# Own key stores ahead of late loads, and first maxima on 128 padded rows, in a three-attention block on eight cores

## The chip, the cores and the metric

The kernel runs on all eight cores of one Trainium2 chip. Each core computes 128 of the 1024 token rows and needs nothing from the others. The metric is the device time in microseconds of the slowest core, as the median of three executions; lower is better.

## What is computed

One block of a transformer: self attention over the 1024 tokens, cross attention over 6404 context rows, an MLP, and a second attention over the same 6404 context rows after an adaptive layer norm. There are 16 heads of 8 columns. Cut to what matters:

```python
m = silu(mod) @ ada_w + ada_b                       # six shifts, scales and gates
h = layer_norm(x) * (1 + scale_msa) + shift_msa
q, k, v = split(h @ qkv_w + qkv_b, 3)
x = x + (mha(q, k, v) @ self_o_w + self_o_b) * gate_msa          # 1024 keys
q = layer_norm(x, g, b) @ q_w + q_b
k, v = split(context @ kv_w + kv_b, 2)
x = x + mha(q, k, v) @ cross_o_w + cross_o_b                     # 6404 keys
x = x + mlp(layer_norm(x) * (1 + scale_mlp) + shift_mlp) * gate_mlp
xq, xkv = ada_ln(x, cond), ada_ln(context, cond)
return x + mha(xq @ Wq + bq, xkv @ Wkv + bkv) @ Wp + bp          # 6404 keys
```

## The kernel before

There are three attentions in a row: `own` (1024 keys), `cross` and `last` (6404 keys each). Heads are worked in eight pairs. Keys come in chunks of 512; a chunk is projected by TensorE, ScalarE brings it out twice (`kf` in fp32 at L529, its bf16 first part `kp` at L537), and VectorE or GpSimd splits the rest into two more bf16 parts (L728 to L730, or L480 to L484), so that three bf16 parts stand for one fp32 key. The parts go to DRAM (L373 for own and last on the queue of SyncE, SP; L492 for cross on GpSimd's queue) and come back with the heads of a pair in rows: `load_pair` (L390) puts the two heads of a pair into one of four ring buffers `keys`, head 0 in rows 3 to 50 and head 1 in rows 67 to 114. Rows 0 to 2 and 64 to 66 hold ones (L358); with them a product subtracts the maximum of a query.

For each pair the kernel first finds the maximum of every query's scores: TensorE multiplies the queries of one head with 512 keys (L996, 51 of 128 rows), VectorE reduces it from PSUM (L763). When a pair is done, its negated maxima are cut into three bf16 parts (L782 to L789), turned by TensorE (L979) and written into the ones' rows of the queries. Then come the batches: per batch four tiles of 128 keys, eight products of scores (L1012, both heads), one exponential of 1024 columns on ScalarE (L580), and four products with the values (L1028, 17 columns each). The maxima of pair p+1 run between the batches of pair p. Cross and last have 13 batches a pair; in the ramp, the first eight batches of pair 0, three maxima stand in each batch, later two.

Seven chunks of cross keys are projected ahead of `own` (EARLY), the other six beside its batches. `kp` has six slots, so the seventh chunk that is written (the fifth of cross) waits until the first own chunk is stored. The order on every engine is written out in the program; the SP queue issues in order and a wait holds back all that stands behind it. The context for the cross projections, `ctx_t`, is loaded in four pieces (L344); pieces 2 and 3 serve chunks 5 to 8 and 9 to 12. `w` is loaded in three pieces, the last (L399) from block `q` on. `values_out` of the first cross chunk on ScalarE (L549) waits for `ones_and_zeros(CROSS)` of GpSimd (L325 to L330). `queries_in` (L569) brings the placed queries out of PSUM.

Of the kernel before, what the change touches and what calls it, by code (L numbers as in the profile page):

```python
# [25 lines left out]
ACT = mybir.ActivationFunctionType  # L26
AX_X = mybir.AxisListType.X
F32 = mybir.dt.float32
BF16 = mybir.dt.bfloat16

CORES = 8
P = 128
# [7 lines left out]
CTX_TILES = -(-CTX // P)  # L40
SCALE = float(DH) ** -0.5
PARTS = 3
# [18 lines left out]
HEAD_AT = 4  # L61

# [83 lines left out]
def block_program(nc, a, out):  # L146
# [52 lines left out]
    with ExitStack() as ctx:  # L199
        def sb(name, shape, dt=F32):  # L200
            return ctx.enter_context(nc.sbuf_tensor(name, shape, dt))
# [3 lines left out]
        def sem(name):  # L205
            if name not in sems:
                sems[name] = ctx.enter_context(nc.semaphore(name))
            return sems[name]
# [6 lines left out]
        queries = {at.name: sb(f"{at.name}_queries", [P, PAIRS, P], BF16) for at in ATT}  # L215
        values = {at.name: sb(f"{at.name}_values", [P, at.tiles, PAIRS, VW]) for at in ATT}
# [43 lines left out]
        def weight(name, k=0):  # L260
            return w[:, W_AT[name] + k, :]
# [52 lines left out]
        def rows_of(half):  # L314

            return slice(HALF * half, HALF * half + ROWS_USED)

        def place_of(p):

            return (M_BANK if p in PLACED[0] else X_BANK if p in PLACED[1] else O_BANK), p % (PAIRS // 2)  # L320
# [15 lines left out]
        def _(sp):  # L336
# [5 lines left out]
            def load_ctx_t(k):  # L342
                r = slice(CHUNK * CTX_LOADS[k], min(CHUNK * CTX_LOADS[k + 1], CTX))
                sp.dma_start(ctx_t[:, r], a["ctx_t"][:, r]).then_inc(sem(f"ctx_t_loaded{k}"), 16)  # L344
# [11 lines left out]
            for r in ring:  # L356
                for half in range(2):
                    sp.dma_start(r[HALF * half:HALF * half + PARTS, :].bitcast(F32), a["ones"]).then_inc(sem("ones_loaded"), 16)  # L358
            for k in range(2, len(CTX_LOADS) - 1):
                load_ctx_t(k)  # L360

# [37 lines left out]
            sp.dma_start(w[:, W_EARLY:, :], a["w"][:, W_EARLY:, :]).then_inc(sem("w_loaded"), 16)  # L399
            for c in chunks["own"]:  # L400
                store_keys(c)

            wait_keys(OWN)
            for p in range(SLOTS):
                load_pair(OWN, p)
# [30 lines left out]
        def _(pool):  # L436
# [33 lines left out]
            ones_and_zeros(pool, OWN, 4)  # L470
            ones_and_zeros(pool, CROSS, 4)
# [42 lines left out]
        def _(act):  # L514
# [50 lines left out]
            def queries_in(at):  # L565
                for n, pairs in enumerate(PLACED):
                    act.wait_ge(sem(f"{at.name}_q_rows"), n + 1)
                    bank, k = place_of(pairs[0])
                    nc.scalar.activation(queries[at.name][:, pairs[0]:pairs[-1] + 1, :],  # L569
                                         ps[:, bank, k * P:(k + len(pairs)) * P].rearrange("r (p q) -> r p q", q=P),  # L570
                                         ACT.Copy).then_inc(sem(f"{at.name}_q_placed"), 1)
# [60 lines left out]
            token_queries(CROSS)  # L632
            queries_in(CROSS)
# [276 lines left out]
        def _(pe):  # L910
# [59 lines left out]
            def event(at, e):  # L970
# [23 lines left out]
                for k, c in enumerate(chunks):  # L994
                    c0, width = c * CHUNK, at.chunk_width(c)
                    last = nc.tensor.matmul(ps[:, bank + k, 0:width], queries[at.name][rows_of(half), p, :],  # L996
                                            ring[n % SLOTS][rows_of(half), at.ring_at + c0:at.ring_at + c0 + width],
                                            start=True, stop=True)
# [44 lines left out]
            def attend(at):  # L1043
# [51 lines left out]
                pe.wait_ge(sem(f"{at.name}_heads_t"), 1)  # L1095
                nc.tensor.matmul(ps[:, X_BANK, P:2 * P], heads_t[:, :], weight(OUT[at.name][1]), start=True, stop=True
# [38 lines left out]
            pe.wait_ge(sem("w_loaded"), 16)  # L1135
# [68 lines left out]
```

## Time and profile before

| | us |
|---|---|
| median of three runs | 522.56 (522.02 to 526.02) |
| the profiled execution, its own time | 529.05 |
| span of its slowest core (core 5) | 527.2 |
| spans of the eight cores | 514.6 to 527.2 |
| busy: TensorE / VectorE / ScalarE / GpSimd | 439.7 / 378.7 / 301.3 / 86.0 |
| chain that ended last: TensorE / VectorE / DMA | 54% / 25% / 11% |

The median and the profiled execution are different executions of the same kernel. The profile counts from the first instruction of a core; 1.85 us of the profiled time lie outside the span. The first 53 us are projections and loads, `own` runs to about 111 us, `cross` from about 123 to 331, the MLP to about 345, `last` to the end. TensorE's granted clock is printed as a share of full speed: 1.00 is 2.4 GHz, 0.50 is 1.2 GHz.

### The profile page before, as it was taken

The numbers are of one execution on the slowest core, as the hardware profiler recorded it, in microseconds if no ns is written. First come the engines' busy times: TensorE is split into PE (matmuls) and PEld (weight loads), VectorE is DVE, ScalarE is ACT, GpSimd is POOL, SyncE is SP. The second block draws the span as 40 slices with busy tenths as digits, with TensorE's granted clock in tenths as the row PEclk, the third lists the DMA queues.
The fourth block names the chain that finished last, engine by engine and source line by source line (L and its number), as shares of the span: only waits on it lengthen the run. The fifth ranks groups of instructions, "written<-read, shape, count | busy, mean of one in ns | idle before, by whom it ended". The sixth has DMA issues, their size and how long they took to land.

```text
span 527.2 us, 11190 instructions; the slowest of 8 cores (514.6 to 527.2 us)
## 1 busy us (share of the span) xinstructions
PE 439.7 (83%) x4550; PEld 207.6 (39%) x4550; DVE 378.7 (72%) x905; ACT 301.3 (57%) x377; POOL 86.0 (16%) x111
## 2 busy tenths in 40 slices
PE   5962399736889999999999989566899999999975
PEld 4641144312423444444544443321334444444432
DVE  4554678644977998899999960258769999999910
ACT  1733056611333767677777679320337777677685
POOL 3211045520400221133222221000000000000000
PEclk8895579965855999999999999755559999999999
DMA  7985725993200716454411002991006415600000
GB/s 197 283 201 101 101 61 114 161 191 81 82 15 1 115 52 143 96 101 94 103 52 42 31 31 53 152 168 18 2 1 95 77 33 82 96 2 1 2 1 6
DMA packets 16683, 42.69 MB, mean 81 GB/s; under 512 B 3756, under 2 KB 10032, under 8 KB 14944
## 3 DMA queue, kind: packets, MB, share of 16 engines
q1 hardware_dynamic: 15224, 37.06, 35.7%
q0 software_dynamic: 1408, 4.92, 4.3%
q8 instruction: 36, 0.59, 0.5%
q14 instruction: 15, 0.12, 0.1%
HBM read 31.28 MB, written 10.69 MB: 80 GB/s over the span
## 4 chain that ended last, share of the span: by engine, by line
PE 54%; DVE 25%; DMA 11%; issue 4%; ACT 3%; SPq 1%; POOL 0%; POOLq 0%; ACTq 0%; DVEq 0%
PE ps L1028 19%; DVE max_part L763 17%; PE ps L996 16%; PE ps L1012 9%; DMA own_k_parts<-kp 4%; PE ps L935 4%; DMA cross_k_parts<-kp 3%; ACT probs L580 2%; PE ps L945 2%; DMA keys<-own_k_parts 2%; PE ps L917 2%; DVE xh L692 2%; DMA w<-in_w 2%; SPq L390 1%; PE ps L1039 1%
## 5 line engine op out<-in xcount | busy, mean ns | idle before, releaser
L763 DVE TENSOR_REDUCE max_part<-ps 128x1 f32<-128x512 f32 (+2 forms) x422 | 280.1, 697 | 54.6 <-PE ps L996 50.8
L580 ACT ACTIVATE probs<-ps 128x1024 f32<-128x1024 f32 (+1 forms) x224 | 224.4, 1009 | 127.2 <-PE ps L1012 124.7
L996 PE MATMUL ps<-keys,cross_queries 51*128 51x512 bf16 (+1 forms) x208 | 79.6, 419 | 14.1 <-DVE max_part L763 7.2
L996 PE MATMUL ps<-keys,last_queries 51*128 51x512 bf16 (+1 forms) x208 | 83.0, 438 | 7.5 <-DVE max_part L763 6.6
L1028 PE MATMUL ps<-probs,last_values 128*17 128x256 f32 x816 | 69.4, 408 | 2.2 <-ACT probs L580 1.5
L1028 PE MATMUL ps<-probs,cross_values 128*17 128x256 f32 x816 | 69.6, 408 | 1.6 <-ACT probs L580 1.5
L1012 PE MATMUL ps<-last_queries,keys 51*128 51x128 bf16 x816 | 61.4, 228 | 0.5 <-DVE last_queries L757 0.5
L1012 PE MATMUL ps<-cross_queries,keys 51*128 51x128 bf16 x816 | 61.1, 227 | 0.0
L996 PEld LDWEIGHTS ps<-keys,cross_queries 51*128 51x128 bf16 x208 | 18.6, 95 | 75.4 <-DVE max_part L763 49.5
L1012 PEld LDWEIGHTS ps<-last_queries,keys 51*128 51x128 bf16 x816 | 40.6, 98 | 10.1 <-issue 7.6
L1012 PEld LDWEIGHTS ps<-cross_queries,keys 51*128 51x128 bf16 x816 | 40.5, 98 | 10.0 <-issue 7.3
L996 PEld LDWEIGHTS ps<-keys,last_queries 51*128 51x128 bf16 x208 | 18.7, 96 | 64.6 <-DVE max_part L763 57.5
L462 POOL TENSOR_TENSOR rstd<-mv,minus_half 128x4 f32<-128x4 f32 (+2 forms) x19 | 17.2, 908 | 130.7 <-DVE mv L683 130.7
L480 POOL TENSOR_TENSOR kr<-kf,kp 128x512 f32<-128x512 f32 (+1 forms) x19 | 21.0, 1105 | 92.2 <-ACT kp L537 92.2
L797 DVE TENSOR_REDUCE num<-ps 128x16 f32<-128x64 f32 x24 | 4.2, 214 | 42.7 <-PE ps L1039 42.7
L529 ACT ACTIVATE kf<-ps,cols 128x512 f32<-128x512 f32 (+1 forms) x28 | 18.9, 674 | 18.1 <-PE ps L935 17.8
L537 ACT ACTIVATE kp<-ps,cols 128x512 bf16<-128x512 f32 (+1 forms) x28 | 18.7, 668 | 10.5 <-DMA own_k_parts<-kp 10.5
L692 DVE TENSOR_SCALAR xh<-nat,mv,rstd 128x128 f32<-128x128 f32 (+1 forms) x59 | 24.5, 437 | 0.1
L1028 PEld LDWEIGHTS ps<-probs,last_values 128*17 128x17 f32 x816 | 14.0, 97 | 24.5 <-issue 17.1
L1028 PEld LDWEIGHTS ps<-probs,cross_values 128*17 128x17 f32 x816 | 14.2, 97 | 23.8 <-issue 14.6
L935 PE MATMUL ps<-last_values,w 128*128 128x512 f32 (+1 forms) x26 | 15.5, 682 | 8.9 <-ACT kp L537 8.8
L996 PE MATMUL ps<-keys,own_queries 51*128 51x512 bf16 x32 | 13.0, 468 | 11.8 <-DMA keys<-own_k_parts 8.9
(125 smaller groups left out, 401.6 us busy)
## 6 DMA issues: line engine op xcount, KB each, us to landing
keys<-last_k_parts SPq DMA_DIRECT2D x48, 200.1 KB, 8.2
keys<-cross_k_parts SPq DMA_DIRECT2D x24, 200.1 KB, 7.6
cross_k_parts<-kp POOLq DMA_DIRECT2D x12, 384.0 KB, 9.8
last_k_parts<-kp SPq DMA_DIRECT2D x12, 384.0 KB, 4.1
keys<-cross_k_parts SPq DMA_DIRECT2D x24, 160.0 KB, 12.7
nat<-in_ctx SPq DMA_DIRECT2D x12, 256.0 KB, 3.3
keys<-own_k_parts SPq DMA_DIRECT2D x48, 32.0 KB, 3.6
last_values<-in_ctx_t SPq DMA_DIRECT2D x1, 1024.0 KB, 16.1
```

Source lines behind the costliest of these rows:

```text
L462: nc.gpsimd.tensor_tensor(rstd[:, slot, 0:tiles], mv[:, slot, 0:tiles, 1], minus_half[:, 0:tiles], ALU.pow).then_inc(sem("roots"), 1)
L480: nc.gpsimd.tensor_tensor(kr[:, i, r], kf[:, i, r], parts(0), ALU.subtract).then_inc(sem("pool_split"), 1)
L529: nc.scalar.activation(kf[:, c.index % 2, 0:c.rows], ps[:, banks(c)[1], 0:c.rows], ACT.Identity, bias=KEYS[c.at.name][1])
L537: nc.scalar.activation(kp[:, c.index % STORES, SLOT_OF[0], 0:c.rows], ps[:, banks(c)[1], 0:c.rows], ACT.Identity, bias=KEYS[c.at.name][1]) ...
L580: nc.scalar.activation(probs[:, g % 2, :, 0:n, :].rearrange("p s t q -> p s (t q)"), src, ACT.Exp, scale=SCALE).then_inc(sem(f"{at.name}_e ...
L692: return nc.vector.tensor_scalar(target, source, mv[0:r, slot, t, 0:1], rstd[0:r, slot, t:t + 1], ALU.subtract, ALU.mult)
L763: nc.vector.tensor_reduce(max_part[:, p % 2, half, k:k + 1], src.rearrange("p b n -> p (b n)"), AX_X, ALU.max).then_inc(sem(f"{at.name}_ma ...
L917: last = nc.tensor.transpose(ps[:, banks(c)[0], t * P:t * P + r], xh[0:r, c.index % 2, t, :], ident[0:r, 0:r])
L935: nc.tensor.matmul(ps[:, banks(c)[1], 0:c.rows], KEYS[c.at.name][0], source(c)[:, 0:c.rows], start=True, stop=True).then_inc(sem("keyed"), 1)
L996: last = nc.tensor.matmul(ps[:, bank + k, 0:width], queries[at.name][rows_of(half), p, :], ring[n % SLOTS][rows_of(half), at.ring_at + c0: ...
L1012: last = nc.tensor.matmul(ps[:, S_BANK + 2 * (g % 2) + half, n * P:(n + 1) * P], keys[rows_of(half), at.ring_at + t * P:at.ring_at + (t + ...
L1028: last = nc.tensor.matmul(ps[32 * n:32 * n + VW, O_BANK, 0:2 * P], values[at.name][:, t, p, :], probs[:, g % 2, :, n, :], start=(t < TILES ...
```

## The change

Three edits that touch each other.

**The SP queue.** The two own key stores are issued right behind the early loads. The ones, the pieces 2 and 3 of `ctx_t` and the late part of `w`, which stood ahead of them, come behind, in part between the loads of the own pairs. The ones now wait until GpSimd has cleared the rings. TensorE's wait for the late weights moves from the start of `own` to its output product.

```diff
-            for r in ring:
-                for half in range(2):
-                    sp.dma_start(r[HALF * half:HALF * half + PARTS, :].bitcast(F32), a["ones"]).then_inc(sem("ones_loaded"), 16)
-            for k in range(2, len(CTX_LOADS) - 1):
-                load_ctx_t(k)
...
-            sp.dma_start(w[:, W_EARLY:, :], a["w"][:, W_EARLY:, :]).then_inc(sem("w_loaded"), 16)
             for c in chunks["own"]:
                 store_keys(c)
-
+            load_ctx_t(2)
+            sp.wait_ge(sem("rows_cleared"), 1 + SLOTS * PIECES)
+            for r in ring:
+                for half in range(2):
+                    sp.dma_start(r[HALF * half:HALF * half + PARTS, :].bitcast(F32), a["ones"]).then_inc(sem("ones_loaded"), 16)
             wait_keys(OWN)
-            for p in range(SLOTS):
+            load_pair(OWN, 0)
+            load_ctx_t(3)
+            load_pair(OWN, 1)
+            sp.dma_start(w[:, W_EARLY:, :], a["w"][:, W_EARLY:, :]).then_inc(sem("w_loaded"), 16)
+            for p in range(2, SLOTS):
                 load_pair(OWN, p)
...
+                if at is OWN:
+
+                    pe.wait_ge(sem("w_loaded"), 16)
                 nc.tensor.matmul(ps[:, X_BANK, P:2 * P], heads_t[:, :], weight(OUT[at.name][1]), start=True, stop=True
...
             pe.wait_ge(sem("mods_ready"), 3)
-            pe.wait_ge(sem("w_loaded"), 16)
```

**GpSimd** clears the four rings in 32 pieces and the padded queries, ahead of the ones and zeros of the cross values.

```diff
             ones_and_zeros(pool, OWN, 4)
+            nc.gpsimd.memset(padded[:, :, :].bitcast(F32), 0.0).then_inc(sem("rows_cleared"), 1)
+            wide_cols = CTX_TILES * P // PIECES
+            for r in ring:
+                for k in range(PIECES):
+                    nc.gpsimd.memset(r[:, k * wide_cols:(k + 1) * wide_cols].bitcast(F32), 0.0
+                                     ).then_inc(sem("rows_cleared"), 1)
             ones_and_zeros(pool, CROSS, 4)
```

**The maxima of pairs 0 and 1** of cross and last multiply all 128 rows. The queries of each head have a copy of their own in `padded_queries` with zeros in the other head's 64 rows; ScalarE makes it with four more copies of 64 rows per attention. From pair 2 on the maxima are as before, and those of `own` are untouched.

```diff
+PIECES = 8
+PADDED = 2
...
+        padded = sb("padded_queries", [P, PADDED, 2 * P], BF16)
...
+                    for p in pairs if at is not OWN else []:
+                        for half in range(2 if p < PADDED else 0):
+                            rows, k1 = slice(HALF * half, HALF * (half + 1)), place_of(p)[1]
+                            nc.scalar.activation(padded[rows, p, half * P:(half + 1) * P],
+                                                 ps[rows, bank, k1 * P:(k1 + 1) * P], ACT.Copy)
...
+            act.wait_ge(sem("rows_cleared"), 1)
             queries_in(CROSS)
...
-                    last = nc.tensor.matmul(ps[:, bank + k, 0:width], queries[at.name][rows_of(half), p, :],
-                                            ring[n % SLOTS][rows_of(half), at.ring_at + c0:at.ring_at + c0 + width],
+                    rows, q = rows_of(half), queries[at.name][rows_of(half), p, :]
+                    if at is not OWN and p < PADDED:
+                        rows, q = slice(0, P), padded[:, p, half * P:(half + 1) * P]
+                    last = nc.tensor.matmul(ps[:, bank + k, 0:width], q,
+                                            ring[n % SLOTS][rows, at.ring_at + c0:at.ring_at + c0 + width],
```

On the queue of SP, from the early loads to the own pairs, the rows stand so before (`last_values<-in_ctx_t` is a piece of `ctx_t`, `own_k_parts<-kp` the own stores, `keys<-own_k_parts` six loads a pair):

```order
L355 DMA wide<-in_rows 128x768
L358 DMA keys<-in_ones 3x3264 x8
L344 DMA last_values<-in_ctx_t 128x2048
L344 DMA last_values<-in_ctx_t 128x1796
L399 DMA w<-in_w 128x1920
L373 DMA own_k_parts<-kp 128x3x512 [waits keys_split] x2
L390 DMA keys<-own_k_parts 16x1024 [waits own_keys_stored1,own_keys_stored0]
L390 DMA keys<-own_k_parts 16x1024 x23
```

And now:

```order
L358 DMA wide<-in_rows 128x768
L370 DMA own_k_parts<-kp 128x3x512 [waits keys_split] x2
L347 DMA last_values<-in_ctx_t 128x2048
L402 DMA keys<-in_ones 3x3264 [waits rows_cleared]
L402 DMA keys<-in_ones 3x3264 x7
L387 DMA keys<-own_k_parts 16x1024 [waits own_keys_stored1,own_keys_stored0]
L387 DMA keys<-own_k_parts 16x1024 x5
L347 DMA last_values<-in_ctx_t 128x1796
L387 DMA keys<-own_k_parts 16x1024 x6
L407 DMA w<-in_w 128x1920
L387 DMA keys<-own_k_parts 16x1024 x12
```

The own stores have moved ahead of eleven issues, and the ones stand behind a new wait.

On GpSimd, behind the last root of the own statistics, now:

```order
L333 MEMSET own_values 128x64 [waits own_q_normed]
L475 MEMSET padded_queries 128x256
L479 MEMSET keys 128x408 x32
L328 MEMSET cross_values 128x136
L330 MEMSET cross_values 4x8 [waits pool]
L333 MEMSET cross_values 128x400
L502 DMA cross_k_parts<-kp 128x3x512 [waits keys_split] x7
```

Before, the rows for `padded_queries` and `keys` were not there, so 33 fills now stand ahead of the three on `cross_values` and of the seven cross stores.

On TensorE, one batch in the ramp of cross, before:

```order
L996 MATMUL ps<-keys,cross_queries 128x512 [waits cross_max_free]
L1012 MATMUL ps<-cross_queries,keys 128x128 [waits cross_exps]
L1012 MATMUL ps<-cross_queries,keys 128x128 x7
L996 MATMUL ps<-keys,cross_queries 128x512 [waits cross_max_free] x2
L1028 MATMUL ps<-probs,cross_values 17x256 [waits cross_exps]
L1028 MATMUL ps<-probs,cross_values 17x256 x3
```

And the same batch now:

```order
L1015 MATMUL ps<-keys,padded_queries 128x512 [waits cross_max_free]
L1031 MATMUL ps<-cross_queries,keys 128x128 [waits cross_exps]
L1031 MATMUL ps<-cross_queries,keys 128x128 x7
L1015 MATMUL ps<-keys,padded_queries 128x512 [waits cross_max_free] x2
L1047 MATMUL ps<-probs,cross_values 17x256 [waits cross_exps]
L1047 MATMUL ps<-probs,cross_values 17x256 x3
```

The order is the same; only the maxima read the padded queries and all rows of the ring.

## Rows read from the trace of the kernel before

**Rows 1.** The page, granted TensorE clock in 40 slices of the span, in tenths.

```profile
PEclk8895579965855999999999999755559999999999
```

**Rows 2.** DMA issues: out<-in, queue, count, KB each, median us to landing.

```profile
last_k_parts<-kp SPq DMA_DIRECT2D x12, 384.0 KB, 4.1
...
own_k_parts<-kp SPq DMA_DIRECT2D x2, 384.0 KB, 23.2
```

**Rows 3.** Timeline of the SP queue: start us, us, line, transfer, count.

```profile
8.24 3.60 SPq L358 DMA_DIRECT2D keys<-in_ones  x8
...
19.51 2.17 SPq L373 DMA_DIRECT2D own_k_parts<-kp  x2
44.83 11.75 SPq L390 DMA_DIRECT2D keys<-own_k_parts  x24
```

**Rows 4.** Timeline of ScalarE: start us, us, operation, in brackets the idle time before.

```profile
22.75 0.60 ACT L549 ACTIVATE cross_values<-ps 128x512 f32<-128x512 f32 x1
23.23 1.19 ACT L569 ACTIVATE own_queries<-ps 128x128 bf16<-128x128 f32 x3
...
42.40 0.69 ACT L537 ACTIVATE kp<-ps,cols 128x512 bf16<-128x512 f32 x1 [9.93 <-DMA own_k_parts<-kp]
...
116.81 0.28 ACT L569 ACTIVATE cross_queries<-ps 128x128 bf16<-128x128 f32 x1 [1.57 <-PE ps L966]
```

**Rows 5.** GpSimd's instructions by shape: count, busy us, mean ns.

```profile
L449 POOL MEMSET place<- 128x1536 f32 x1 | 1.4, 1377 | 0.1
...
L437 POOL MEMSET ident<- 128x128 f32 x1 | 0.2, 204 | 0.3 <-POOLq L1198 0.3
```

**Rows 6.** Timeline of GpSimd, where the fills of the cross values begin and end.

```profile
14.87 0.24 POOL L325 MEMSET cross_values<- 128x136 f32 x1
...
15.21 0.80 POOL L330 MEMSET cross_values<- 128x400 f32 x1
```

**Rows 7.** Timeline of VectorE: splits of early chunks, first reductions of own.

```profile
29.58 0.69 DVE L728 TENSOR_TENSOR kr<-kf,kp 128x512 f32<-128x512 f32 x1 [1.66 <-ACT kp L537]
...
31.38 0.15 DVE L861 TENSOR_TENSOR shifts<-ps,cols 128x1 f32<-128x1 f32 x1
...
33.14 0.69 DVE L728 TENSOR_TENSOR kr<-kf,kp 128x512 f32<-128x512 f32 x1
...
54.20 2.36 DVE L763 TENSOR_REDUCE max_part<-ps 128x1 f32<-128x1024 f32 x2 [4.82 <-PE ps L996]
...
61.30 2.68 DVE L763 TENSOR_REDUCE max_part<-ps 128x1 f32<-128x512 f32 x4 [2.85 <-PE ps L996]
```

**Rows 8.** The chain that ended last, to 130 us: start us, us, what.

```profile
104.57 13.85 DMA cross_k_parts<-kp
```

**Rows 9.** Stretches: us, busy us (count) of PE, PEld, DVE, ACT, POOL, clock, DMA, GB/s.

```profile
145.70:165.90 20.20, 18.05 (x135) 6.32 (x134) 15.17 (x32) 7.04 (x8) 1.02 (x1) 0.50 0.00 1
165.90:170.80 4.90, 4.90 (x47) 1.74 (x46) 3.96 (x13) 2.30 (x3) 0.00 (x0) 0.51 0.01 3
178.00:184.00 6.00, 5.93 (x76) 3.34 (x72) 5.82 (x12) 4.57 (x5) 2.93 (x3) 1.00 0.78 102
...
356.40:363.40 7.00, 6.19 (x12) 0.77 (x12) 7.00 (x7) 0.00 (x0) 0.00 (x0) 0.50 0.12 20
370.40:390.50 20.10, 17.95 (x134) 6.31 (x133) 13.67 (x22) 6.71 (x7) 0.00 (x0) 0.50 0.01 2
```

**Rows 10.** The same view in the MLP, where TensorE works on 128 rows.

```profile
336.00:340.00 4.00, 2.93 (x11) 2.34 (x11) 0.50 (x3) 1.26 (x5) 0.00 (x0) 0.50 1.01 154
340.00:344.00 4.00, 1.61 (x8) 1.40 (x7) 1.48 (x6) 0.35 (x2) 0.55 (x1) 0.83 1.03 160
```

**Rows 11.** Timeline of TensorE in the ramps, at half clock: start us, us, operation, count.

```profile
148.09 0.61 PE L996 MATMUL ps<-keys,cross_queries 51*128 51x512 bf16 x1 [0.27 <-DVE max_part L763]
148.63 1.05 PE L1028 MATMUL ps<-probs,cross_values 128*17 128x256 f32 x8
...
367.44 0.61 PE L1012 MATMUL ps<-last_queries,keys 51*128 51x128 bf16 x8 [0.55 <-DVE last_queries L757]
```

## The prediction, made blind

> **What bounds the kernel now.** I read the granted clock of the page first, then the timelines of the first 60 us, then the stretches at which the clock is low. In [rows 1] the reader is to see two valleys at tenths 5 and 6 beside the start: around slices 10 to 12 (132 to 171 us, the beginning of cross) and 25 to 29 (330 to 395 us, MLP and the beginning of last). TensorE ran there at 1.2 GHz, elsewhere mostly at 2.4.
>
> The start is bound by a DMA queue. The two own stores are issued at 19.5 us [rows 3] but take 23.2 us to land, where stores of the same size take 4.1 us elsewhere [rows 2]: pieces 2 and 3 of the context and the late weights were issued just ahead. Two things wait for them. ScalarE stands 9.93 us, to 42.40, because the fifth cross chunk needs a slot of `kp` [rows 4], and SP begins with the own pairs only at 44.83 [rows 3]. So the first reduction of an own maximum starts at 54.20, after 4.82 us of waiting, and pair 1 adds another wait of 2.85 us at 61.30 [rows 7].
>
> The ramps of cross and last are bound by TensorE at half clock. From 145.7 to 165.9 us, seven batches, the clock is 0.50, and VectorE, with three reductions a batch, is busy 15.17 of 20.20 us; in last it is 13.67 of 20.10 [rows 9]. At full clock, later in cross, VectorE is busy 5.82 of 6.00 us [rows 9]: it is then the bound.
>
> **The start, step by step.** GpSimd's clears begin where the fills of the cross values began, at 14.87 [rows 6]. A piece has 408 columns of fp32. Fills of 128 and 1536 columns take 204 and 1377 ns [rows 5], so a column costs (1377 - 204) / 1408 = 0.833 ns and a piece 204 + 280 x 0.833 = 437 ns; without the part that does not grow with columns it is 340 ns. Thirty-two are 10.9 to 14.0 us. I take 12.5 with the padded queries, so they end at 27.4. The upper bound is the fill of 400 strided columns, 0.80 us [rows 6]: 25.6 us, to 40.5. The fills of the cross values follow (14.87 to 16.01 in [rows 6], 1.14 us), so `cross_ones` is ready at 28.5 instead of 16.0.
>
> Queued behind it on ScalarE is `values_out` of the first cross chunk, which began at 22.75 and now waits 5.8 us. Behind it stand the own queries and all further chunks: 0.60 + 1.19 us [rows 4], then two copies of chunk 1, each of 0.69 [rows 4], so chunk 1 can be split at 28.5 + 0.60 + 1.19 + 1.38 = 31.7. A split takes VectorE 31.38 - 29.58 = 1.80 us, and once 33.14 - 31.38 = 1.76 us of modulation stand between [rows 7]. Six splits and that make 12.6 us: VectorE is free for maxima at 44.3. Copies of ScalarE (three a chunk, under 2 us) lie beside this. I find no second reason to wait there: stores issued at 19.5 land by 26 at the 4 to 6 us of a queue that holds no late loads, long before the slot is wanted at about 37.
>
> SP stands at its new wait until 27.4, then issues eight ones (3.60 us) and the six loads of pair 0 (11.75 / 24 = 0.49 each, 2.9 us) [rows 3]: 33.9, landing some 4 us later at 38, ahead of 44.3. Pair 1 is issued by 37.4 after one piece of context and lands behind its 0.9 MB, in the low forties; it is wanted near 50. Piece 2 of the context, for the chunks from the sixth on, is issued at 22 instead of 12 and has about 15 us; piece 3 and the late weights serve work past 60 us. These moves cost nothing as long as that work starts no earlier; without cover each would cost its landing, some 4 us.
>
> So the first reduction moves from 54.20 to 44.3, which is 9.9 us, and of the 2.85 us for pair 1 I count 2.5. I take 0.9 off for handshakes between engines: **11.5 us**. Bounds: with clears to 40.5 everything shifts 13.1 us and the gain is about -0.6, nothing; with 10.9 us of clears and an own stage that begins at full clock it is perhaps 14. Behind own, the last cross store takes 13.85 us to land [rows 8], and cross waits for it. That delay is one of loads issued in the same stage and it moves with them, so I carry the 11.5 us to the end.
>
> **The ramps.** The padded maxima do the same 512 columns. Their price is that a 128-row product cannot run beside the scores of the other half, as a 51-row one can; their possible return is the clock. In which places did the clock rise? After 2.93 busy of 4 us with 128-row products in the MLP (0.50 in 336 to 340, 0.83 in the next 4 us) [rows 10]; and at the end of the ramp, after 4.90 us in which TensorE had no idle time [rows 9]. It did not rise in 356.4 to 363.4 with 51-row maxima and 6.19 of 7 us busy, nor in 20 us of ramp with 18.05 busy [rows 9]. Padded maxima are 128-row work, and as they no longer overlap the scores, a batch at half clock leaves TensorE little or no idle time. Both resemble the places with a rise, so I expect one in the first few us of each ramp if not before. Which of the two matters the trace does not settle.
>
> At full clock the ramp goes at VectorE's pace. That returns at most its idle time: 20.20 - 15.17 = 5.0 us plus 0.9 us in 165.9 to 170.8 for cross, 20.10 - 13.67 = 6.4 plus as much for last, 13.3 together [rows 9]. If the clock rises only after 4.9 us, as it did there, I lose that share of the idle, 1.2 + 1.6 us: **10.5 us**. The maxima of pair 0 ahead of the ramp return nothing: VectorE is busy 7.00 of 7.00 us there [rows 9].
>
> The four small copies cost 0.28 us each by the nearest row [rows 4]. In cross they lie behind the loads of the keys. In last two stand ahead of the first maxima: **-0.6 us**; the other two come behind the start of pair 0 and are hidden.
>
> The sum: 529.05 - 11.5 - 10.5 + 0.6 = 507.65 for the profiled execution. It is 1.2% above the median of its runs, 522.56, so I scale: 507.65 / 529.05 x 522.56 = 501.4, and say **501 us**.
>
> The Trainium skill, in TensorEngine Tiling, section Key Properties, says that changing the tiling mode drains TensorE. By that rule the padded maxima speak against this change, as each batch now alternates between whole-array maxima, 64-row scores and narrow value products. The trace has no row with such a change between maxima and scores; a drain at each is the third rival below.
>
> **The rivals.** *Everything lifts the clock early*: the padded maxima of pair 0 raise it before the ramp (13.3 instead of 10.5), and the start gains 14. Then 529.05 - 14 - 13.3 + 0.6 = 502.4, or 496. For it speaks that in pair 0 every busy microsecond is now a 128-row one, against it that TensorE still waits for VectorE there. Chance 0.15.
>
> *The clears gate the start*: at the price of strided fills the start gives nothing. 529.05 + 0.6 + 0.6 - 10.5 = 519.75, or 513. Against it speak the contiguous fills [rows 5]. Chance 0.12.
>
> *The padding only costs, on the other side of zero*: the clock stays at 0.50, and every product drains before the next shape. Standing alone, a maximum takes 0.61 us, eight scores 0.61, the value products 1.05 [rows 11]: 3 x 0.61 + 0.61 + 1.05 = 3.49 us for a batch with three maxima, where seven now take 20.20, 2.89 each; with two maxima 2.88, where 4.90 us hold 2.5, 1.96 each. Seven times 0.60 and five times 0.92 are 8.8 us an attention, 17.6 for two. Then 529.05 - 11.5 + 0.6 + 17.6 = 535.8, or 529, slower by 1.3%. At no drain at all the overlap costs nothing, since TensorE had 2.15 us idle in the seven batches. It decides from about 5.5 us an attention on, where the gain of the start is used up; at half of 8.8 it is 527, or 520.5. That the clock never rises speaks against [rows 9] and [rows 10]. Chance 0.13, of it 0.04 slower by over 1%, 0.07 within, 0.02 faster.
>
> **How the numbers follow.** The forecast has 0.60, its own range 495 to 507. The range for 8 in 10 takes the early clock and the gating clears in: 494 to 513. What 1% is, 5.2 us, is about what a measurement of this kernel can tell from no change. Faster by over 1% (under 517.3): 0.60 + 0.15 + 0.12 + 0.02 = 0.89. Within 1%: 0.07. Slower: 0.04.
>
> **What would show it.** In the profile after, the own stores land in 4 to 6 us, ScalarE's long wait is a shorter one for GpSimd near 23 to 29 us, the clears take 12 us with about 0.4 us a piece, and the first own reduction starts near 44. The granted clock in the ramps is 1.00 within 5 us, VectorE is busy nearly all of the ramp, and a batch with three maxima takes 2.1 to 2.3 us. I am wrong if the clears run past 33 us, if a late piece of the context holds TensorE, if the clock is 0.50 through the ramps, or if what own gains is waited for again before the first maxima of cross.

## The result and the profile after

| | before | after |
|---|---|---|
| median of four runs each, same chip | 523.12 us (522.02 to 526.02) | 512.38 us (510.58 to 514.85) |
| the profiled execution, its own time | 529.05 us | 514.07 us |
| spans of the eight cores | 514.6 to 527.2 us | 502.3 to 512.2 us |
| granted clock, mean of a core | 0.851 to 0.873 | 0.914 to 0.929 |

The ratio is **0.976, 95% interval 0.972 to 0.980**: faster by 2.4%. That is 11 us above the forecast 501, outside its own range of 495 to 507 and 0.6 us inside the wide range of 494 to 513. The ramps gained by the forecast mechanism, and more than forecast. The start gained at its first reduction as forecast, but almost nothing of that lasted. In some executions of these kernels the cores of one die run at a lower granted clock and the time is some per cent longer; every ratio here leaves such executions out, and the rows of e6, whose trace is of one, are of a core with the usual clock.

The page of after, against [rows 1]: both valleys are gone but for a few slices.

```profile
span 512.2 us, 11224 instructions; the slowest of 8 cores (502.3 to 512.2 us)
PEclk9868589976889999999999999668799999999988
```

**The start on core 5**, the core of the rows ahead of the prediction. First the queue of SP, against [rows 3] (start, us, line, transfer, count):

```profile
19.28 2.17 SPq L370 DMA_DIRECT2D own_k_parts<-kp  x2
...
27.92 3.18 SPq L402 DMA_DIRECT2D keys<-in_ones  x8
31.22 2.80 SPq L387 DMA_DIRECT2D keys<-own_k_parts  x6
...
37.85 0.46 SPq L407 DMA_DIRECT2D w<-in_w  x1
38.35 5.92 SPq L387 DMA_DIRECT2D keys<-own_k_parts  x12
```

The DMA issues of the same core, against [rows 2] (KB each, median us to landing):

```profile
w<-in_w SPq DMA_DIRECT2D x1, 960.0 KB, 14.5
...
own_k_parts<-kp SPq DMA_DIRECT2D x2, 384.0 KB, 3.4
```

GpSimd's clears and ScalarE's wait behind them, against [rows 6] and [rows 4]:

```profile
14.77 13.12 POOL L479 MEMSET keys<- 128x408 f32 x32
...
28.14 0.80 POOL L333 MEMSET cross_values<- 128x400 f32 x1
```

```profile
29.03 0.60 ACT L559 ACTIVATE cross_values<-ps 128x512 f32<-128x512 f32 x1 [6.80 <-POOL cross_values L333]
```

VectorE's first own reductions, against [rows 7], and TensorE's first maximum of pair 2:

```profile
45.28 2.35 DVE L779 TENSOR_REDUCE max_part<-ps 128x1 f32<-128x1024 f32 x2
...
49.61 2.69 DVE L779 TENSOR_REDUCE max_part<-ps 128x1 f32<-128x512 f32 x4
...
58.95 2.08 DVE L779 TENSOR_REDUCE max_part<-ps 128x1 f32<-128x512 f32 x3 [5.66 <-PE ps L1015]
```

```profile
58.33 0.58 PE L1015 MATMUL ps<-keys,own_queries 51*128 51x512 bf16 x1 [6.76 <-issue]
```

The stores land in 3.4 us instead of 23.2. Pair 0 starts at 45.28, 8.9 us earlier than in [rows 7]; pair 1 at 49.61, 11.7 us earlier, and without the wait of 2.85 us in brackets. Then the new stall: the loads of pairs 2 and 3 are issued from 38.35 on, behind piece 3 of the context and 960 KB of late weights, which themselves take 14.5 us to land, to 52.4. The last of the six loads of pair 2 lands at 58.24. TensorE gets its first maximum of pair 2 only at 58.33, after 6.76 us without work; the scores of pair 0 stand behind that maximum in its order, and VectorE stands 5.66 us. The first three stretches show that the DMA engines were full from 44 to 56 us, while TensorE had little to do and in the last 4 us nothing (us, busy us (count) of PE, PEld, DVE, ACT, POOL, clock, DMA, GB/s):

```profile
44.00:48.00 4.00, 0.43 (x3) 0.00 (x0) 3.90 (x6) 0.00 (x0) 1.18 (x2) 0.50 1.01 272
48.00:52.00 4.00, 2.61 (x6) 0.51 (x6) 3.26 (x10) 0.00 (x0) 0.00 (x0) 0.50 1.05 230
52.00:56.00 4.00, 0.00 (x0) 0.00 (x0) 1.12 (x6) 0.00 (x0) 0.00 (x0) 0.50 1.05 158
...
136.00:156.00 20.00, 18.56 (x195) 6.38 (x187) 18.73 (x46) 10.16 (x10) 1.02 (x1) 0.94 0.01 2
...
350.00:360.00 10.00, 8.97 (x60) 2.83 (x60) 5.78 (x10) 3.37 (x4) 0.00 (x0) 0.51 0.01 2
360.00:375.00 15.00, 14.28 (x159) 5.09 (x158) 14.00 (x28) 8.53 (x9) 0.00 (x0) 0.99 0.00 1
```

**The ramps** are the last three lines, against [rows 9]. In 20 us of the ramp of cross TensorE now does 195 products instead of 135, at clock 0.94 instead of 0.50, and VectorE is busy 18.73 us instead of 15.17: it has become the bound. In last the first 10 us still go at 0.51, the rest at 0.99.

**The slowest core** is another one now, core 6, and it shows something that the prediction does not have. Its VectorE, GpSimd and SP:

```profile
16.42 9.76 DVE L745 CAST kp<-kr 128x512 bf16<-128x512 f32 x1
26.21 0.69 DVE L746 TENSOR_TENSOR kp<-kr,kp 128x512 bf16<-128x512 f32 x1
```

```profile
13.51 12.23 POOL L479 MEMSET keys<- 128x408 f32 x32
```

```profile
26.93 2.16 SPq L370 DMA_DIRECT2D own_k_parts<-kp  x2
```

A cast of the own split, 0.64 us on core 5, lasts 9.76 us here: to 26.18, half a microsecond after the 32 clears end at 25.74. The own stores wait for it and start 7.7 us later than on core 5.

**Where 15 us went.** I took the same events in both traces and their medians over the eight cores (gain: median of the eight differences, which is not always the difference of the two medians):

| event (start, us) | before | after | gain |
|---|---|---|---|
| own stores issued | 18.6 | 18.5 | 0.1 |
| first reduction of own | 49.6 | 44.6 | 4.9 |
| second pair of own: maxima written into the queries | 63.5 | 62.8 | -0.1 |
| heads of own done | 103.4 | 102.5 | 0.4 |
| first reduction of cross | 116.7 | 115.5 | 1.5 |
| pair 0 of cross: maxima written (ramp begins) | 136.5 | 132.9 | 3.5 |
| pair 1 of cross: maxima written (ramp over) | 166.5 | 156.7 | 9.3 |
| first reduction of last | 343.4 | 334.2 | 8.3 |
| pair 0 of last: maxima written | 361.1 | 350.5 | 9.8 |
| pair 1 of last: maxima written | 391.2 | 375.3 | 15.5 |
| end | 521.0 | 505.5 | 15.0 |

The start's gain of 4.9 us is given back by the second own pair. The ramps return 9.3 - 3.5 = 5.8 us in cross and 15.5 - 9.8 = 5.7 in last, the maxima of pair 0 ahead of them 2.0 and 1.5, together 15.0. The 1.5 us by which the first reduction of cross comes earlier are lost again, 1.0 between the ramp of cross and `last`, 0.5 behind the ramp of last. These 15.0 us are between two profiled executions; between the medians of four it is 10.7, as the profiled execution of before lies 5.9 us above its median and that of after 1.7. What differs in the executions without a trace is not known.

### The profile page after: what moved, and what is told of

Same layout as the page of the kernel before. It is cut to its first block, busy times and chain, and to the rows that moved or that the text cites. A ratio compares the mean times of both kernels' runs of the same rounds, so it can differ in the third digit from the quotient of the medians.

```text
span 512.2 us, 11224 instructions; the slowest of 8 cores (502.3 to 512.2 us)
## 1 busy us (share of the span) xinstructions
PE 422.5 (82%) x4541; PEld 201.9 (39%) x4550; DVE 385.6 (75%) x905; ACT 303.8 (59%) x385; POOL 98.7 (19%) x144
## 4 chain that ended last, share of the span: by engine, by line
PE 50%; DVE 31%; DMA 8%; issue 5%; ACT 4%; SPq 2%; POOL 0%; POOLq 0%; ACTq 0%
DVE max_part L779 19%; PE ps L1047 17%; PE ps L1015 14%; PE ps L1031 9%; PE ps L951 4%; DMA keys<-own_k_parts 3%; ACT probs L595 3%; DMA cross_k_parts<-kp 2%; DVE xh L708 2%; DVE kp L745 2%; PE ps L961 2%; SPq L387 2%; PE ps L933 2%; DVE stats L686 1%; DVE max_parts L798 1%
## 5 line engine op out<-in xcount | busy, mean ns | idle before, releaser
L1047 PE MATMUL ps<-probs,cross_values 128*17 128x256 f32 x816 | 65.7, 387 | 1.6 <-ACT probs L595 1.5
L1015 PE MATMUL ps<-keys,cross_queries 51*128 51x512 bf16 (+1 forms) x156 | 56.8, 378 | 4.0 <-DVE max_part L779 3.2
L1015 PE MATMUL ps<-keys,last_queries 51*128 51x512 bf16 (+1 forms) x156 | 56.8, 378 | 1.4 <-DVE max_part L779 1.3
L1031 PE MATMUL ps<-last_queries,keys 51*128 51x128 bf16 x816 | 56.5, 223 | 1.5 <-issue 0.7
L1031 PE MATMUL ps<-cross_queries,keys 51*128 51x128 bf16 x816 | 55.9, 220 | 1.0 <-DVE max_part L779 0.5
L1015 PE MATMUL ps<-keys,padded_queries 128*128 128x512 bf16 (+1 forms) x95 | 36.4, 438 | 15.4 <-DVE max_part L779 8.3
L1031 PEld LDWEIGHTS ps<-cross_queries,keys 51*128 51x128 bf16 x816 | 36.7, 95 | 11.4 <-issue 8.9
L1015 PEld LDWEIGHTS ps<-keys,cross_queries 51*128 51x128 bf16 x156 | 14.4, 92 | 50.1 <-DVE max_part L779 30.6
L1015 PEld LDWEIGHTS ps<-keys,last_queries 51*128 51x128 bf16 x156 | 14.4, 93 | 39.9 <-DVE max_part L779 33.0
L1015 PEld LDWEIGHTS ps<-keys,padded_queries 128*128 128x128 bf16 x104 | 9.2, 102 | 41.1 <-DVE max_part L779 31.6
```

What stands on the lines that cost most here:

```text
L1015: last = nc.tensor.matmul(ps[:, bank + k, 0:width], q, ring[n % SLOTS][rows, at.ring_at + c0:at.ring_at + c0 + width], start=True, stop=True)
L1031: last = nc.tensor.matmul(ps[:, S_BANK + 2 * (g % 2) + half, n * P:(n + 1) * P], keys[rows_of(half), at.ring_at + t * P:at.ring_at + (t + ...
L1047: last = nc.tensor.matmul(ps[32 * n:32 * n + VW, O_BANK, 0:2 * P], values[at.name][:, t, p, :], probs[:, g % 2, :, n, :], start=(t < TILES ...
```

## The experiments

Each ratio is against runs of the kernel before, measured beside it on the same chip. The changed kernel, e1 to e4, e5 to e8, and e9 with e10 are four such groups; the last two have the same chip number on record, at different times. Every kernel computes the whole block.

### e1: all own pairs ahead of the late loads

```diff
-            load_pair(OWN, 0)
+            for p in range(SLOTS):
+                load_pair(OWN, p)
             load_ctx_t(3)
-            load_pair(OWN, 1)
             sp.dma_start(w[:, W_EARLY:, :], a["w"][:, W_EARLY:, :]).then_inc(sem("w_loaded"), 16)
-            for p in range(2, SLOTS):
-                load_pair(OWN, p)
```

> The changed kernel with one edit: all four own pairs are issued ahead of piece 3 of the context and of the late weights. Theory A (what own gained at its first reduction is lost again because pairs 1 and 2 land behind the late loads): from the first to the second turn of own it takes about 9 us again instead of some 14, and the time falls by 4 to 5 us, to about 508. Theory B (the loads of the pairs are slow because all transfers of 36 to 60 us share the DMA engines, the cross stores above all, whatever their order): the second turn stays where it is and the time stays at 512.

Measured: **506.77 us, ratio 0.963 (0.957 to 0.968)**. VectorE of core 5, the three lines that stand above for after:

```profile
44.17 2.35 DVE L777 TENSOR_REDUCE max_part<-ps 128x1 f32<-128x1024 f32 x2
...
48.51 2.70 DVE L777 TENSOR_REDUCE max_part<-ps 128x1 f32<-128x512 f32 x4
...
52.12 2.08 DVE L777 TENSOR_REDUCE max_part<-ps 128x1 f32<-128x512 f32 x3
```

Pair 2 follows pair 0 after 7.95 us instead of 13.67, and the 5.66 us in brackets are gone. In the medians over the cores the first two own pairs are 7.7 us apart instead of some 14, own is done at 97.5 instead of 102.5, and the end comes at 502.2 instead of 505.5. Only the order of the loads differs, so the stall at 52 us came from the late loads ahead of pairs 2 and 3. The edit moves the pairs ahead of piece 3 of the context and of the weights at once, so how the stall divides between these two is not shown. Of the 5.0 us gained in own 1.7 are lost again before the end; where was not tried.

### e2: the change without the padding

```diff
-                        for half in range(2 if p < PADDED else 0):
+                        for half in range(0):
...
-                    if at is not OWN and p < PADDED:
+                    if False:
```

The clears and the new order of the queue stay; the maxima are the 51-row ones of before and the small copies are gone.

> The changed kernel with the maxima of pairs 0 and 1 on 51 rows as before and without the four copies; the queue order and the clears stay. Theory A (the queue part returns nothing by the end of own, the padding returns all): the clock is 0.50 in both ramps again and the time is 523 to 527, no better than the kernel before. Theory B (the ramps gain because the work arrives earlier or because PE meets them warmer, not by the rows): clock and time stay near 512.

Measured: **ratio 1.003 (0.998 to 1.009)**: the start by itself brings nothing that can be measured. Stretches of core 5, ahead of the ramp of cross (the second line is a part of the first), in it, and in last:

```profile
114.00:132.00 18.00, 17.32 (x64) 7.33 (x62) 13.36 (x12) 4.50 (x7) 2.91 (x3) 0.50 0.33 89
...
119.00:129.00 10.00, 10.00 (x38) 4.72 (x35) 6.28 (x6) 3.24 (x5) 2.91 (x3) 0.50 0.28 76
...
140.00:160.00 20.00, 17.84 (x134) 6.29 (x133) 14.97 (x32) 6.83 (x8) 1.02 (x1) 0.50 0.01 2
340.00:364.00 24.00, 16.37 (x72) 5.07 (x71) 18.43 (x27) 4.65 (x7) 0.00 (x0) 0.50 0.72 97
```

The ramps are as before, 0.50 and 134 products in 20 us, and the cores end at 520.4 in the median instead of 505.5 in after. So, as far as that interval can tell, the padding is the whole gain of the change. The first two lines bear on a question that the prediction left open, whether 128-row work or the absence of idle time goes with the rise. TensorE is busy 17.32 of 18.00 us here, for 10 us of them without a pause, and the clock stays at 0.50: on this core the absence of idle time did not bring the rise. That 128-row work brings it does not follow, as 128-row projections stand among the 51-row maxima of this stretch too. (On the other seven cores of this run the stretch has a mean clock of 0.66 to 0.78.)

### e3 and e4: the fills of the cross values ahead of the clears

The idea was to end ScalarE's wait of 6.80 us by moving three short fills ahead of the clears: e3 is the changed kernel with that, e4 is e1 with that.

```diff
             ones_and_zeros(pool, OWN, 4)
+            ones_and_zeros(pool, CROSS, 4)
             nc.gpsimd.memset(padded[:, :, :].bitcast(F32), 0.0).then_inc(sem("rows_cleared"), 1)
...
-            ones_and_zeros(pool, CROSS, 4)
```

> The changed kernel with the fills of the cross values ahead of the 33 clears on GpSimd. Theory A: ScalarE no longer waits 6.8 us for them and the first own reduction moves from 44.6 to about 39 us (then the keys bound it: ones behind the clears, one pair, a landing), but pair 2 still lands near 58, so the time stays within 2 us of 512. Theory B (ScalarE's stall is what holds own): the time falls by the 5 to 6 us, to about 506.

> Both edits: fills of the cross values first, all own pairs ahead of the late loads. Theory A: the two gains add only here, first own reduction near 39 us, second turn of own near 48 to 52 us instead of 63, time 500 to 504. Theory B (one of the two is not a bound): no better than the better of the two alone.

Measured: **e3 0.993 (0.989 to 0.997), e4 0.978 (0.971 to 0.985)**, each worse than its parent (0.976 on its chip, and 0.963 on this one). Core 5 of e3, VectorE, GpSimd and SP:

```profile
16.97 10.16 DVE L745 CAST kp<-kr 128x512 bf16<-128x512 f32 x1
27.17 0.69 DVE L746 TENSOR_TENSOR kp<-kr,kp 128x512 bf16<-128x512 f32 x1
```

```profile
14.82 12.04 POOL L480 MEMSET keys<- 128x408 f32 x32
```

```profile
27.89 2.17 SPq L370 DMA_DIRECT2D own_k_parts<-kp  x2
```

What core 6 showed in after is here on all eight cores, and in e4 on seven: the first cast of the own split starts some 2 us after the clears have begun and ends 0.3 us after the last of them, 10.2 to 10.5 us later. The own stores start at 27 to 30 us and the first own reduction is at 51.8 in the median, against 44.6. ScalarE's wait for the fills did end, but on core 5 ScalarE stands 7.93 us for VectorE instead, and what the clears held up cost more.

The one free core of e4, core 0, shows that even there the wait was only the first of two. VectorE and TensorE of that core:

```profile
39.99 0.69 DVE L744 TENSOR_TENSOR kp<-kr,kp 128x512 bf16<-128x512 f32 x1
49.59 2.36 DVE L777 TENSOR_REDUCE max_part<-ps 128x1 f32<-128x1024 f32 x2 [8.90 <-PE ps L1013]
```

```profile
48.54 1.04 PE L1013 MATMUL ps<-keys,own_queries 51*128 51x512 bf16 x4 [13.08 <-DMA keys<-own_k_parts]
```

Its splits are done at 40.7, where the forecast for after had 44.3, but pair 0 lands only at 48.5: SP's wait for the clears lasts to 28.5, the loads go out from 31.5 on, and the stretches show the DMA engines full from 36 to 48 us (share 1.02 to 1.10); the cross stores, issued from 28.4 on by GpSimd, are in flight then too. Earlier splits alone return nothing here; the loads have to come earlier too, which is what e8 does.

### e5: the changed kernel again

> The changed kernel itself, beside the next three. Theory A (the first own split sometimes finds GpSimd's clears holding its memory port, as on one core of eight in the first profile, and then waits for the last of them, some 10 us): most cores store their own keys near 18 us, a core that is caught near 27, and the time is 508 to 516 as the number of caught cores falls. Theory B (core 6 was slow for another reason): no core has a cast of more than 1 us in the first split.

Measured: **0.971 (0.964 to 0.977)**. No core is held here, the first casts take 0.45 to 0.77 us, and the spans are 505.1 to 509.8 us. Core 1, GpSimd and VectorE:

```profile
13.43 13.13 POOL L479 MEMSET keys<- 128x408 f32 x32
```

```profile
16.34 0.47 DVE L745 CAST kp<-kr 128x512 bf16<-128x512 f32 x1
```

The cast begins 2.91 us into the clears, just as on core 6 of after (16.42 - 13.51), and slips through in 0.47 us. The clears then take 13.13 us; where the cast is held they take 12.0 to 12.2. The start of the cast to a hundredth of a microsecond does not decide it; what does stays open. In the traces of the six kernels whose clears stand where the changed kernel has them (after, e1, e2, e5, e6 and e7) core 6 of after is the only one of 48 cores that is held; there the cast begins 2.8 to 3.2 us into the clears, in e3 and e4, with 15 of 16 held, 1.9 to 2.2. Core 6 was the slowest in all four runs of after, in two of them by 1.1 us or less; whether its cast was held in the three without a trace is not known. With no held core in its trace the kernel has 0.971, with one 0.976, and the intervals overlap: a held core explains little of the 11 us that the forecast missed.

### e6 and e7: padding on one pair only

Both start from e1. e6 pads pair 0, whose maxima run ahead of the ramp; e7 pads pair 1, whose maxima run in it.

```diff
-                        for half in range(2 if p < PADDED else 0):
+                        for half in range(2 if p == 0 else 0):
...
-                    if at is not OWN and p < PADDED:
+                    if at is not OWN and p == 0:
```

In e7 both lines have `p == 1`.

> The kernel with all own pairs ahead of the late loads, with padded maxima in pair 0 only; the ramps of pair 0's batches have 51-row maxima again. Theory A (each stretch is lifted by its own 128-row maxima): the clock is at 1.00 in the maxima of pair 0, falls at their end and stays at 0.50 through the ramp; first to second turn of cross and last take 30 us again instead of 24.5, time 11 to 12 us longer than with both, about 518. Theory B (once lifted by pair 0 the clock holds): the ramps stay at 24 to 25 us, time 507.

> The same kernel with padded maxima in pair 1 only, those that stand in the ramp. Theory A: the clock is low in pair 0's maxima but rises within some 5 to 10 us of the ramp's begin; the ramps take 25 to 27 us, the maxima of pair 0 1.5 to 2 us more than with both; time 509 to 512. Theory B (pair 0 must lift it): the ramps stay at half clock, 30 us or more as the padded maxima no longer overlap the scores; time 520 or more.

Measured: **e6 0.978 (0.972 to 0.983), e7 0.962 (0.957 to 0.967)**. Stretches of core 7 in e6 (pair 0 of cross, ramp of cross, ramp of last):

```profile
116.00:126.00 10.00, 7.55 (x32) 3.30 (x32) 9.96 (x11) 4.24 (x7) 2.92 (x3) 1.00 0.37 110
133.00:153.00 20.00, 17.88 (x134) 6.27 (x134) 15.06 (x33) 7.21 (x8) 1.02 (x1) 0.50 0.00 1
352.00:376.00 24.00, 21.13 (x160) 7.69 (x161) 16.33 (x27) 9.11 (x9) 0.00 (x0) 0.50 0.01 2
```

And of core 7 in e7, two stretches in the ramps:

```profile
132.00:152.00 20.00, 18.30 (x196) 6.43 (x196) 19.76 (x49) 11.08 (x11) 1.02 (x1) 1.00 0.04 12
...
358.00:372.00 14.00, 13.28 (x156) 4.96 (x150) 13.24 (x26) 8.19 (x8) 0.00 (x0) 1.00 0.00 1
```

In e6 the clock is full in pair 0, falls as its maxima end and stays at half through both ramps, some 30 us each, as before. In e7 it rises in the ramps, which take 24.0 and 24.6 us in the median of the cores (24.3 and 25.1 in after). So a clock that was up before the ramp did not stay up in it, and the padding of pair 1 is what shortens the ramps. By which property of the padded products it does so is not separated: they use all rows, and they also no longer run beside the scores.

### e8 and e10: the rings cleared early and elsewhere

From e1: three of the four rings are cleared by ScalarE in six pieces, right behind its first activation, from 3.2 us on, where it has nothing else to do; GpSimd clears the fourth and the padded queries at once at the program's start; the ones are loaded ahead of the own stores. e10 is the same kernel once more, at a later time; the record has the same chip number for both, so that it was another chip is not shown.

```diff
-            for c in chunks["own"]:
-                store_keys(c)
-            load_ctx_t(2)
-            sp.wait_ge(sem("rows_cleared"), 1 + SLOTS * PIECES)
+            sp.wait_ge(sem("rows_cleared"), 1 + PIECES)
+            sp.wait_ge(sem("rings_cleared"), 2 * (SLOTS - 1))
...
+            for c in chunks["own"]:
+                store_keys(c)
+            load_ctx_t(2)
...
+            nc.gpsimd.memset(padded[:, :, :].bitcast(F32), 0.0).then_inc(sem("rows_cleared"), 1)
+            wide_cols = CTX_TILES * P // PIECES
+            for k in range(PIECES):
+                nc.gpsimd.memset(ring[-1][:, k * wide_cols:(k + 1) * wide_cols].bitcast(F32), 0.0
...
+            for r in ring[:-1]:
+                for k in range(2):
+                    nc.scalar.activation(r[:, k * half_ring:(k + 1) * half_ring].bitcast(F32),
+                                         col("cond").broadcast_to([P, half_ring // 2]), ACT.Identity, scale=0.0
...
```

> The kernel with all own pairs ahead of the late loads, and with the clears moved into idle time at the very start: three rings by ScalarE (2.7 to about 12 us), the fourth and the padded queries by GpSimd (3.4 to 7 us); the ones are loaded ahead of the own stores. Theory A (the clears cost the start: ScalarE's wait for the cross fills, the ones behind them, and the held casts): own stores near 18 us, no long cast, first own reduction 35 to 38 instead of 44.4, time 497 to 501. Theory B (something else holds own at 44, such as the splits on VectorE or the landing of the pairs): first reduction at 42 to 44, time 505 to 508.

> The kernel of e8_clears_early unchanged, on another chip. Theory A (its gain is the start: no train of fills on GpSimd beside the casts, own stores early, all own pairs ahead of the late loads): ratio to the kernel before 0.945 to 0.960 as in e8 (0.9532), no first cast of the own split over 1 us on any core, first own reduction near 40 us in the median of the cores. Theory B (e8 owed part of its ratio to a slow kernel before on its chip, 528 us): 0.960 to 0.968, as e1 and e7.

Measured: **e8 0.953 (0.946 to 0.960), e10 0.948 (0.942 to 0.954; 499.63 us)**, the fastest kernel here. Core 5 of e10, GpSimd, ScalarE, and VectorE:

```profile
3.59 3.14 POOL L460 MEMSET keys<- 128x408 f32 x8
```

```profile
3.17 8.80 ACT L628 ACTIVATE keys<-cols 128x1632 f32<-128x1632 f32 x6
```

```profile
18.68 0.43 DVE L749 CAST kp<-kr 128x512 bf16<-128x512 f32 x1
...
41.23 2.35 DVE L783 TENSOR_REDUCE max_part<-ps 128x1 f32<-128x1024 f32 x2
```

With no train of fills beside the split, the first cast takes 0.43 us on all eight cores of both runs, ScalarE waits for no fill, and the first own reduction is at 40.0 and 40.5 in the medians, 4 us earlier than in e1. Own is done at 93 instead of 97.5, and the end comes at 496.5 and 496.9 instead of 502.2. In e1 no cast was held either (0.47 to 0.60 us), so this gain over e1 does not come from held casts; it is put down to ScalarE's wait and to the ones that waited for the clears, which e8 removes together.

### e9: e8 with padding on pair 1 only

> The kernel of e8_clears_early with only pair 1 padded in cross and last, so two small copies fewer an attention, and the 51-row maxima back in pair 0. Theory A (the maxima that run inside the ramp lift the ramp; those of pair 0 give only their own stretch): pair 0 takes 1.4 to 3 us longer in each attention, of which the later rise of the clock gives back little; ratio 0 to 1% above that of e8 on the same chip. Theory B (pair 0 needs no padding, since it is bound by VectorE): the same within 0.3%, or faster by the copies, some 0.5 us.

Measured: **0.956 (0.950 to 0.963)**, 503.32 us against 499.63 for e10 on the same chip. The two intervals overlap at their edges. In the traces the maxima of pair 0 take 19.9 us in cross and 17.6 in last (medians of the cores), against 17.4 and 16.2 in e10: 3.9 us. The ramps behind them are 1.1 and 0.4 us shorter in e9 and give some of that back, and the cores end 2.3 us later. So pair 0's own padding is worth some 2 to 4 us; e7 has the same 2.4 and 1.4 us in its traces against e1, but its ratio could not tell so little.

## Why the prediction was right, and where it was wrong

**The forecast as a whole: right in its direction, and in the wide range partly by luck.** The 512.38 us lie in the range of 494 to 513 only because that takes in the rival *the clears gate the start*, at 513. Its outcome came, a start that gives nothing, but not its mechanism: the clears ended at 27.89, not at 40.5. (Its sum leaves out the 0.9 us taken off for handshakes: 11.5 - 13.1 is -1.6, not -0.6, and its price 514.) The 11.5 us of the start did not last, and the ramps and pair 0 made up 4.5 of them by giving 15.0 instead of 10.5. One of the signs of being wrong that the prediction named came true: what own gained was waited for again before the first maxima of cross.

**The own stores and the clears: right.** Forecast were landings of 4 to 6 us (3.4), clears to 27.4 (27.89) at about 0.4 us a piece (13.12 / 32 = 0.41), a wait of 5.8 us at ScalarE (6.80), the first reduction at 44.3 (45.28) and the end of pair 1's wait. On core 5 each came within 1 us.

**"These moves cost nothing": wrong.** The step named what serves work past 60 us and what pair 1 has ahead of it. It did not ask what stands behind the late weights on the queue: pairs 2 and 3. Their maxima are wanted at 53 us (45.28 plus the 7.95 us that e1 has between pair 0 and pair 2) and came at 58.95: 5.7 us lost, the wait of 5.66. That small loads behind bulk loads land late could have been read from [rows 2], where the own stores took 23.2 us behind the same weights and two pieces of the context. The stall was moved along the queue, not removed.

**"I carry the 11.5 us to the end": wrong, twice more.** It was worked out on core 5, where the first reduction of before stood at 54.20; the median of the eight cores was 49.6, so the typical gain there is 4.9 us, not 9.9. And the fills were priced, not what they do to VectorE beside them: on core 6 a cast stood for 9.76 us, its first reduction came at 50.73, and this core was the slowest of the execution, by 2.9 us. The Trainium skill, in SBUF — State Buffer, section SBUF: two separate sides, says that VectorE in some of its modes and GpSimd share a pair of ports under an exclusive lock, and that the one that comes second waits for the whole instruction of the other. Core 5 agrees with that, with a first cast of 0.64 us where 0.43 is usual: 0.21 longer, less than one fill of 0.41. The held casts do not: some 25 fills, one after another at 12.23 / 32 = 0.38 us each, went ahead of one cast. That the fills are the cause is shown as far as runs can: the held cast ends within half a microsecond of the last clear on every core that has it, moving three fills spread it to 15 of 16 cores (e3, e4), and without a train beside the split none of the 24 cores of e8, e9 and e10 had it.

Of the 11.5 us the median core kept 0.4 to the end of own, and e2 puts the whole start at 1.003. With the stall (e1) and the waits for the clears (e8) taken out, own is done 10 us earlier than before (103.4 to 93): the forecast size of the start was there to be had, but not with this order.

**The ramps: the mechanism right, the size too small.** Forecast 10.5 us in all; measured 5.8 + 5.7 = 11.5 in the ramps and 2.0 + 1.5 in the maxima of pair 0, together 15.0. The ramps' sum was only 1 us off: VectorE becomes the bound, as its 18.73 of 20.00 us show, and a batch with three maxima takes 2.13 us where 2.1 to 2.3 was forecast. TensorE in the ramp of cross, core 5 of after, one batch to the next:

```profile
138.49 0.63 PE L1047 MATMUL ps<-probs,cross_values 128*17 128x256 f32 x8
...
140.62 0.63 PE L1047 MATMUL ps<-probs,cross_values 128*17 128x256 f32 x8
```

The step that failed is "the maxima of pair 0 ahead of the ramp return nothing". It rested on 356.4 to 363.4 in [rows 9], where VectorE was busy 7.00 of 7.00 us; in the 7.4 us just ahead of that, before, it was busy only 5.96, and TensorE was at half clock there too:

```profile
349.00:356.40 7.40, 5.74 (x31) 2.46 (x29) 5.96 (x6) 2.37 (x3) 0.00 (x0) 0.50 1.01 168
```

The copies ahead of the first maxima of last came as priced: on core 5 TensorE waits 1.02 us there instead of 0.46, 0.56 for the forecast 0.6.

**The rise "within 5 us": half right.** On the eight cores of after the clock falls as pair 0 ends and is up again 3 to 7 us later in cross, as forecast, but 7 to 10 us later in last: that is the line with 0.51 from 350 to 360. So the rival with the early clock was right in pair 0 and wrong in the ramp, for the clock that was up did not last.

**The padding only costs: wrong.** 0.976 against 1.003 without it. Whether TensorE drains at each change of shape these runs cannot tell: VectorE is busy 18.73 of 20.00 us of the ramp, and would hide a short one.

**Scaling: wrong.** I took 1.2% off because the profiled execution of before was that much slower than its median. After's was 514.07, 0.3% above its own. Unscaled, the sum was 507.65 against 514.07: 6.4 us off. Scaled, it was 11 us off the median.

## What to carry to other kernels

When a bulk transfer is moved out of the way of one consumer on an in-order queue, list everything that now stands behind it, to the last small load, and when each is wanted. A long train of fills on GpSimd beside fp32 work on VectorE is a risk to the first cast that meets it (16 of 64 traced cores here); put it on an idle engine or where VectorE is idle. And where a stretch of narrow matmuls sits at half clock with VectorE part idle, zero-padding the contraction to all rows can pay and return the clock, as it did here, but only in the stretch that is padded.

## What was not expected of the hardware

- A VectorE cast (128x512, fp32 to bf16) beside 32 GpSimd fills (128x408 fp32, about 0.4 us each) takes 0.43 to 0.77 us, or it stands until the whole train is over, 9.8 to 10.5 us: one core of eight in after, none of 40 in e1, e2, e5, e6 and e7, eight in e3, seven in e4. What decides between the two is open.
- TensorE busy 17.32 of 18.00 us, 10 us of them without a pause, with 51-row maxima and 128-row projections among its work, stayed at 1.2 GHz on one core (e2), and 21.13 of 24 us in e6; in e7, with 128-row maxima of the same 512 columns, the same ramp rises to 2.4 GHz, and takes 24.6 us instead of 30 (medians of the cores).
